# A four-block vision tower: the order of the products behind the attention probabilities

## The diff under test

The probabilities are applied first: for each image `weigh` forms, for every head, z = (normed image, transposed) times (probabilities, transposed), features on partitions and queries in columns, in fp32; ScalarE copies z out of PSUM in six pieces; `project` then multiplies z by the output weight `wz`, nine fp32 products that accumulate in one bank. The splits of the output weight and of the image into high and low parts are gone. A copy of the normed image with its halves swapped, made by two DMAs, serves the heads with swapped queries, and products with keys beyond the causal limit are left out where a half allows it; the mask and the score blocks are laid out for that. The projection of image k is done in step k + 2, its addition to `h` in step k + 3. The `wte` table comes in three pieces per step over three accumulators; its sum, mean and `fix` are worked out in steps 18 to 23, and `fix` is added to a few images per step from then on. The splits of feed-forward 0's weights are done in steps 4 to 8 by ScalarE, GpSimd and VectorE. The centred layer-norm row stays in PSUM. Taps of the second run of four images are spread over the first two steps.

```diff
+HK = H // 2
+ZT = 3 * HK
+XBUFS = 4
...
-NACC = 2
+NACC = 3
...
-        w3 = sb("w3", [L, 3, GW], F32R)
+        wz = sb("wz", [L, ZT, D])
...
-        xn = [sb(f"xn{q}", [L, 2 * L]) for q in range(2)]
-        xs_hi = [sb(f"xs_hi{q}", [L, 2, L], F32R) for q in range(2)]
-        xs_lo = [sb(f"xs_lo{q}", [L, 2, L], F32R) for q in range(2)]
+        xn = [sb(f"xn{i}", [L, 2 * L]) for i in range(XBUFS)]
+        xsw = [sb(f"xsw{i}", [L, D]) for i in range(XBUFS)]
         xt = [sb(f"xt{q}", [L, 2, L]) for q in range(2)]
         ys = sb("ys", [L, H, L])
...
+        LATE, EARLY = slice(64, 128), slice(0, 64)
+
+        UNITS = ((0, 0, slice(0, 4), 0), (1, 1, slice(6, 10), 1), (2, 2, slice(12, 16), 4),
+                 (3, 0, slice(4, 6), 2), (4, 1, slice(10, 12), 3), (5, 2, slice(16, 18), 5))
+        PIECES = 3
+        WTE_DONE = (WPIECE - NACC + PIECES - 1) // PIECES
+        SUM_AT = WTE_DONE + 2
+        AVG_AT = SUM_AT + NACC
+        FIX_AT = AVG_AT + 1
+        ADD_AT = FIX_AT + 1
+        ADD_RUN = 4
+        FF_AT = 6
...
+            sp.dma_start(wz[:], io["w_z"]).then_inc(wz_in, 16)
+            for k in range(B):
+                i = k % XBUFS
+                sp.wait_ge(xn_ready, 2 * k + 1)
+                sp.dma_start(xsw[i][0:64], xn[i][64:128, 0:D]).then_inc(xsw_in[i], 16)
+                sp.dma_start(xsw[i][64:128], xn[i][0:64, 0:D]).then_inc(xsw_in[i], 16)
+                if k == 1:
+                    sp.dma_start(wte_tail[:], io["wte"][VOCAB - WTAIL:VOCAB, :]).then_inc(tail_in, 16)
+                    sp.dma_start(keep["b2"][:], io["ffn0_b2"].to_broadcast([L, D])).then_inc(ff_in, 16)
+                    load_feed_forward(sp, io, keep, "ffn0", ff_in)
...
             for k in range(B):
...
+                q = k % 2
+                for n in range(NACC + PIECES * k, min(NACC + PIECES * (k + 1), WPIECE)):
+                    wte_piece(n)
+                if k + 2 < B:
+                    rstd_1(k + 2, q)
+                if k + 1 < B:
+                    scale_1(k + 1, 1 - q)
+                if k + 2 < B:
+                    rstd_2(k + 2, q)
+                normalise(k, q)
+                feed_forward_low(k)
...
-                nc.vector.scalar_tensor_tensor(ytmp[:], y_ps[:, 0:D], mv1[:, q, 0:1], ln_g[:], ALU.subtract,
-                                               ALU.mult).then_inc(y_bank_free, 1)
-                dve.wait_ge(y_bank_free, k + 1)
-                nc.vector.scalar_tensor_tensor(ypre[:], ytmp[:], rstd1[:, q:q + 1], ln_b[:], ALU.mult,
+                nc.vector.scalar_tensor_tensor(y_ps[:, 0:D], y_ps[:, 0:D], mv1[:, q, 0:1], ln_g[:], ALU.subtract,
+                                               ALU.mult).then_inc(y_centred, 1)
+                dve.wait_ge(y_centred, k + 1)
+                nc.vector.scalar_tensor_tensor(ypre[:], y_ps[:, 0:D], rstd1[:, q:q + 1], ln_b[:], ALU.mult,
...
-            def low_part(k, q):
...
-            def step(k, q, ahead2, ahead1, back1, back2):
+            def sum_tiles(i):
+
+                lo, hi = ((0, 2 * HK), (2 * HK, ZT))[i]
+                dve.wait_ge(wz_in, 16)
+                nc.vector.tensor_reduce(wz_sum[:, i, :], wz[:, lo:hi, :].rearrange("p t d -> p d t"), AX.X,
+                                        ALU.add).then_inc(wz_summed, 1)
+
+            def sum_wte(a):
+                dve.wait_ge(wte_in[a], 16 * len(range(a, WPIECE, NACC)))
+                nc.vector.tensor_reduce(wte_sum[:, a, :], wte_acc[:, a].rearrange("p (r d) -> p d r", r=WR), AX.X,
+                                        ALU.add).then_inc(wte_summed, 1)
+
...
+            def add_fix(lo, hi):
+                dve.wait_ge(h_added, hi)
+                nc.vector.tensor_tensor(h[:, lo:hi, :], h[:, lo:hi, :], fix[:, None, :].to_broadcast([L, hi - lo, D]),
+                                        ALU.add).then_inc(h_fixed, 1)
+
+            def step(k, q):
                 run, part = (k + 2) // QUAD + 2, (k + 2) % QUAD
-                if back2:
-                    add_to_h(k - 2)
+                if k >= 3:
+                    add_to_h(k - 3)
                 for j in range(3):
-                    if run <= NQUAD:
+                    if j == 1 and k == AVG_AT + 1:
+                        take_avg()
+                    if j == 1 and k == FIX_AT + 1:
+                        take_fix()
+                    if k == 1:
+                        convolve(2, 6 + 2 * j, 8 + 2 * j)
+                    elif k > 1 and run <= NQUAD:
                         convolve(run, 3 * part + j, 3 * part + j + 1)
                     row_max(k, q, j)
-                if ahead1:
-                    low_part(k + 1, 1 - q)
-                if ahead2:
+                    if k == 0:
+                        convolve(2, 2 * j, 2 * j + 2)
+                if k + 2 < B:
                     ln1_a(k + 2, q)
-                if ahead1:
+                if k + 1 < B:
                     scale_0(k + 1, 1 - q)
-                if ahead2:
+                if k + 2 < B:
                     ln1_b(k + 2, q)
                     ln2_a(k + 2, q)
                     ln2_b(k + 2, q)
                 inverse_sum(k, q)
+                if k in (3, 4):
+                    sum_tiles(k - 3)
+                if SUM_AT <= k < SUM_AT + NACC:
+                    sum_wte(k - SUM_AT)
+                if k >= ADD_AT and fixed_in(k)[0] < fixed_in(k)[1]:
+                    add_fix(*fixed_in(k))
+                if k == FF_AT:
+                    dve.wait_ge(ff_hi, 2)
+                    nc.vector.tensor_tensor(w1[64:128, W1_ENDS, :], raw1[64:128, 1, :], f32(w1[64:128, W1_ENDS, :]),
+                                            ALU.subtract).then_inc(ff_lo, 1)
...
+            for k in range(B):
+                step(k, k % 2)
+            for k in range(B - 3, B):
+                add_to_h(k)
+                add_fix(k, k + 1)
...
-            def take_g(k, q, j):
...
+            def take_z(k):
+
+                for i, b, tiles, _ in UNITS:
+                    n = (tiles.stop - tiles.start) * L
+                    act.wait_ge(z_in_bank, 6 * k + i + 1)
+                    nc.scalar.activation(z[:, tiles, :].rearrange("p t l -> p (t l)"), ring[b][:, 0:n],
+                                         ACT.Copy).then_inc(bank_free[b], 1)
...
-            def step(k, q, ahead2, ahead1, back1):
-                if back1:
+            def feed_forward_high(k):
+                if k == FF_AT - 2:
+                    act.wait_ge(ff_in, 16 * (FF_LOADS + 1))
+                    nc.scalar.activation(w1[:, W1_HI, :], raw1[:, 0, :], ACT.Copy).then_inc(ff_hi, 1)
+                if k == FF_AT - 1:
+                    nc.scalar.activation(w1[:, W1_ENDS, :], raw1[:, 1, :], ACT.Copy).then_inc(ff_hi, 1)
+                if k in (FF_AT, FF_AT + 1):
+                    c = slice(0, 3) if k == FF_AT else slice(3, HJ)
+                    nc.scalar.activation(w2[:, c, 0, :], raw2[:, c], ACT.Copy).then_inc(ff_hi, 1)
+
+            def step(k, q):
+                if k > 0:
                     take_probs_t(k - 1)
-                exps(k, q, 0)
-                if ahead1:
+                if k + 1 < B:
                     take_xt(k + 1, 1 - q)
-                exps(k, q, 1)
-                for j in range(5):
-                    take_g(k, q, j)
-                    if j == 1:
-                        exps(k, q, 2)
-                    if ahead2 and j == 2:
-                        relu(k + 2)
-                if ahead2:
-                    high_part(k + 2, q)
+                for j in range(3):
+                    exps(k, q, j)
+                if k + 2 < B:
+                    relu(k + 2)
+                if k > 0:
+                    take_z(k - 1)
+                if k + 2 < B:
+                    normed(k + 2, q)
+                feed_forward_high(k)
...
-            def value_products(k, q, used):
...
-            def attend(k, q):
...
-            def step(k, q, ahead2, ahead1):
-                b0, b1, b2 = (2 * k - 1, 3 * k - 1, 3 * k - 1) if k > 0 else (0, 0, 0)
-                n = 1 if k > 0 else 0
+            def weigh(k):
+
+                x, xs = xn[k % XBUFS], xsw[k % XBUFS]
+                pe.wait_ge(xsw_in[k % XBUFS], 32 * (k // XBUFS + 1))
+
+                def unit(i):
+                    _, b, tiles, _ = UNITS[i]
+                    wait_bank(b)
+                    used[b] += 1
+                    n = tiles.stop - tiles.start
+                    return ring[b][:, 0:n * L].rearrange("p (t l) -> p t l", t=n)
+
+                def whole(plain, swapped, heads):
+                    a, b = unit(plain), unit(swapped)
+                    nc.tensor.matmul(a[:, :, LATE], x[:, 0:L], probs_t[:, 0, heads, LATE], start=True, stop=True)
+                    nc.tensor.matmul(b[:, :, LATE], xs[:, 0:L], probs_t[:, 1, heads, EARLY], start=True, stop=True)
+                    nc.tensor.matmul(a[:, :, EARLY], x[EARLY, 0:L], probs_t[EARLY, 0, heads, EARLY], start=True,
```

(190 more changed lines are left out.)

219 lines of the change are left out of this document (67 added, 152 removed).

## The program it belongs to

```python
def token_mixer(x):                    # x [32, 128, 192, 1]
    h = depthwise_conv7(x) ; y = h @ pw_w.T + pw_b
    y = (y - mean) * rsqrt(var + 1e-6) * ln_g + ln_b
    return relu(y)

def _L0_attn_ref(x, e, p, ln_w, W_qk, W_o, wte):
    xn = _layernorm(x, ln_w)
    avg_wte = jnp.mean(wte, axis=0)                      # wte [50257, 192]
    Q = xn[:, None, :, :] * W_qk[None, :, None, :]       # 12 heads, each 192 wide
    attn = jnp.einsum('bhse,bhte->bhst', Q, Q) / math.sqrt(eb)
    attn = jax.nn.softmax(jnp.where(causal, attn, -jnp.inf), axis=-1)
    Vv = xn[:, None, :, :] - avg_wte
    out = jnp.einsum('bhst,bhte->bhse', attn, Vv)
    out = out * N_reg[None, None, :, None]               # 1 / (position + 1)
    out = out.transpose(0, 2, 1, 3).reshape(xb, sb, H * eb)
    return out @ W_o.T                                   # W_o [192, 2304]

h = token_mixer(x)
h = h + _L0_attn_ref(layernorm(h), ...)                  # the mixing phase
h = h + _L0_ffn_ref(layernorm(h), ...)                   # feed-forward 0
h = h + _L1_attn_ref(layernorm(h), ...)
h = h + _L1_ffn_ref(layernorm(h), ...)                   # feed-forward 1
```

## Baseline

| | before |
|---|---|
| median of 3 runs | 1046.53 us (1046.15 to 1050.63) |
| profiled execution, its own time | 1044.87 us |
| its span | 1043.1 us |
| TensorE busy in the span | 958.4 us (92%) |
| VectorE busy | 793.7 us (76%) |
| ScalarE busy | 593.0 us (57%) |
| GpSimd busy | 356.7 us (34%) |

### One profiled run, no edit

The page is one execution under the profiler, slowest core; times in us unless marked ns, Lnnn a source line. Parts: engine busy times, 40 slices in busy tenths (PEclk is TensorE's granted clock), DMA queues, the critical chain, the costliest instruction groups (busy, mean ns, idle before and its releaser), DMA issues. The chain is left out here.

```text
span 1043.1 us, 23968 instructions
## 1 busy us (share of the span) xinstructions
PE 958.4 (92%) x9250; PEld 839.1 (80%) x9250; DVE 793.7 (76%) x2215; ACT 593.0 (57%) x1823; POOL 356.7 (34%) x279
## 2 busy tenths in 40 slices
PE   2699999999999999999975899996999999789998
PEld 1488788788788787887755899995888888689997
DVE  7888888888888888766796866664777777478784
ACT  2575665666566575576534466362656666356563
POOL 2355655655655654544443222212111120011110
PEclk9899999999999999999996999997999999989999
DMA  7964564564464461000008200002000000000000
GB/s 182 232 125 82 102 122 86 98 122 89 95 123 88 95 122 31 1 2 2 1 1 184 78 1 2 1 5 56 3 3 2 3 3 2 2 8 31 24 31 31
DMA packets 24875, 59.18 MB, mean 57 GB/s; under 512 B 3398, under 2 KB 16315, under 8 KB 24508
## 3 DMA queue, kind: packets, MB, share of 16 engines
q0 software_dynamic: 7056, 38.54, 19.5%
q1 hardware_dynamic: 17708, 19.12, 7.5%
HBM read 54.21 MB, written 3.15 MB: 55 GB/s over the span
## 5 line engine op out<-in xcount | busy, mean ns | idle before, releaser
L501 ACT ACTIVATE probs<-s_ps,nmax 128x128 f32<-128x128 f32 x384 | 141.4, 437 | 7.9 <-DVE nmax L361 7.7
L312 DVE SCALAR_TENSOR_TENSOR conv<-x_pad,taps,conv 96x512 f32<-96x512 f32 (+1 forms) x108 | 124.0, 1166 | 5.3 <-ACT conv L516 5.2
L1090 ACT ACTIVATE gf_f<-hid_ps_f,b 128x256 f32<-128x256 f32 x192 | 79.5, 465 | 81.0 <-PE hid_ps_f L1173 81.0
L495 ACT ACTIVATE probs_t<-ring 128x512 f32<-128x512 f32 x96 | 50.4, 598 | 116.1 <-PE ring L617 116.1
L253 POOL TENSOR_TENSOR rstd<-mv,nhalf 128x1 f32<-128x1 f32 x32 | 60.7, 1898 | 146.5 <-DVE mv L321 146.5
L361 DVE CUSTOM_DVE_ANT_0 s_ps<-s_ps,mask 128x128 f32<-128x128 f32 x384 | 98.6, 316 | 13.7 <-PE s_ps L591 13.7
L501 ACT ACTIVATION_READ_ACCUMULATOR probs<-s_ps,nmax 128x1 f32 x384 | 106.8, 278 | 0.0
L876 POOL TENSOR_TENSOR rstd_f<-mv_f,nhalf 128x2 f32<-128x2 f32 x32 | 32.4, 1012 | 214.8 <-DVE mv_f L919 214.8
L267 POOL TENSOR_TENSOR probs<-probs,rinv 128x1536 f32<-128x1536 f32 x32 | 88.5, 2766 | 48.1 <-DVE rinv L369 48.1
L937 DVE TENSOR_TENSOR gl_f<-gf_f,gh_f 128x512 fp32r<-128x512 f32 x96 | 66.1, 696 | 34.3 <-ACT gh_f L1095 33.1
L1484 ACT ACTIVATE probs_t_a<-bank_a 128x384 f32<-128x384 f32 x128 | 55.6, 490 | 62.4 <-PE bank_a L1545 62.4
(11 more groups left out here) (197 smaller groups left out, 2634.1 us busy)
## 6 DMA issues: line engine op xcount, KB each, us to landing
wte_acc<-in_wte POOLq DMA_DIRECT2D x49, 768.0 KB, 9.8
cls_a<-in_a SPq DMA_DIRECT2D x10, 576.0 KB, 11.3
out<-h SPq DMA_DIRECT2D x16, 192.0 KB, 2.0
x_pad<-in_x SPq DMA_DIRECT2D x2, 1152.0 KB, 22.7
g<-in_w_o SPq DMA_DIRECT2D x1, 1152.0 KB, 8.4
g<-in_w_o SPq DMA_DIRECT2D x2, 576.0 KB, 12.5
raw<-in_ffn_w SPq DMA_DIRECT2D x2, 576.0 KB, 9.1
x_pad<-in_x SPq DMA_DIRECT2D x4, 192.0 KB, 3.1
```

The costliest lines, as they stand in the source:

```text
L312: nc.vector.scalar_tensor_tensor(dst, x_pad[:, c, first:last, t:t + L], taps[:, c, t:t + 1], dst, ALU.mult, ALU.add).then_inc(conv_step, 1)
L501: ins = nc.scalar.activation(probs[:, q, i, :], s_ps[:, j, L * (i % HG):L * (i % HG) + L], ACT.Exp, bias=nmax[:, q, i:i + 1], scale=-1.0, ...
L1090: ins = nc.scalar.activation(gf[:, c, :], hid_ps[i][:, T2 * (c % 2):T2 * (c % 2) + T2], ACT.Gelu, bias=b1[:, c:c + 1])
```

## Timing with the edit

Run time went up by 1.8%.

The changed kernel takes 1063.39 us (median of 4 runs, 1059.99 to 1069.11) against 1046.34 us before (4 runs, 1044.44 to 1050.63): 1.0175 times as long, 95% interval 1.0151 to 1.0199. The profiled execution took 1059.99 us, its span is 1058.2 us, 15.1 us more than before. It is the fastest of the four; the other three show a mean granted clock of 0.966 to 0.972 against its 0.975.

The account below looks back on a forecast made before the run. The prediction took VectorE, through a loop of 14 to 15.5 us a step, to bound the kernel; 24 us from steps with taps, 16 us from six later steps and some 24 us elsewhere made 64 us, so 982 us, range 945 to 1,020.

Parts of the forecast that it names:

- the nine projection products cost 3.1 us: TensorE, each mixing step: nine fp32 products of 192 columns at about 0.35 us each, 3.1 us, replacing the attention product.
- the forecast gain on TensorE, 3.4 us a step: Mixing step: value and attention products go, projection and weighing come; TensorE alone would save 3.4 us, 109 us in all.
- the weighing 3.4 us: TensorE, each mixing step: some 1,920 columns after pairing, at the rate of the fp32 products of 192 columns, 3.4 us.
- VectorE will not let it: Mixing steps: VectorE's own 13.4 us of work, before short waits on GpSimd and ScalarE, keeps TensorE's saving from showing fully.
- the change takes 0.4 us and perhaps 1 us more off VectorE: VectorE's step: 0.4 us of work goes, perhaps 1 us more if ypre, now reading PSUM, gets shorter.
- The loop that was named for the bound: Steps with taps: row maxima, taps, ypre, copies of z, weighing and scores form a loop of 14 to 15.5 us.
- the 64 us that were to be gained: Whole kernel: 24 us from 24 steps with taps, 16 us from six after them, some 24 us elsewhere.
- Some 24 us: Gain from weight splits before the first step, correction after the last, feed-forward's splits, and later steps without table transfers.
- The rival that was given: Mixing steps: three table transfers instead of two lengthen taps and loop beyond 16 us, near 1,055 us; slower given 0.05.

## Looking back

### Why the prediction was wrong

**The main cause.** The change does not make TensorE's step shorter, and TensorE sets the step (one image of the mixing phase). The removed work was 5.86 us of value products (fp32r, five products of 2,304 columns) and 4.04 us of attention products; what came in its place is a projection of 18 fp32 products, 5.86 us, and a weighing of 4.44 us. With 0.08 us elsewhere, the step grew from 15.56 to 16.05 us with TensorE 98.5% busy in both kernels; over the 30 steps between the second and the last image's scores that is 14.7 us, and the profiled span grew by 15.1. With three of the 18 projection products left out the step fell by 0.98 us, their time, and the kernel took 1031.0 us, less than the 1046 us before.

**The step that failed: "the nine projection products cost 3.1 us".** There are 18, not the nine that the prediction and the description of the change give: 12 heads of 192 features are 2,304 rows of the output weight, 18 tiles of 128. The rate was about right (forecast 0.35 us each, measured 0.326). The term was half of what it should have been, 3.1 us against 5.86; with 5.86 in its place the forecast gain on TensorE, 3.4 us a step, shrinks to 0.6, and the next term turns that into a loss of 0.4. The diff had the number: three times half of 12 heads, and tiles up to 18 in its list of copies.

**The second term, "the weighing 3.4 us", was too small as well;** it measured 4.44 us. It was worked out from columns at the rate of wide products. In the trace a product of 256 columns against all 128 keys takes 0.43 to 0.52 us from one start to the next. Two products of 64 keys each, side by side, take 0.63 us for the pair (255.19 to 255.82 in one step), where the column time of one product, 0.44 us, had been counted for both: one after the other they would take 0.86 us at 0.43 each, so this pairing saves about a quarter. Two products of 64 output features each, side by side, take 0.49 us for the pair (255.82 to 256.31), close to what one such product was counted at. The pieces for two heads (products of 128 columns) take 1.53 us, more than half of the 2.91 us of the pieces for four heads. Of the 1.0 us by which the weighing was undercounted, the pairs of 64 keys make 0.4 us (0.63 and 0.42 us where 0.44 and 0.22 had been counted), a wait of 0.24 us for a copy is a second part, and the rest is spread over the other products.

**"VectorE will not let it" was right, but did not get to act.** In the kernel before, with two of five value products left out, TensorE got 2.3 us a step and the kernel took 1043.75 us, 0.9983 of before with an interval that holds 1: VectorE's loop stood at 15.48 us, right behind TensorE's 15.56. (Between 200 and 300 us VectorE waited there for no result of TensorE.) The forecast that the change takes 0.4 us and perhaps 1 us more off VectorE was right in size: with nine projection products the step in which VectorE binds was 14.03 us, 1.45 us below 15.48. `ypre` fell from 1.60 to 0.42 us, and the subtraction of the low part, 0.42 us, is gone. The loop that was named for the bound, through copies, weighing and scores, was not it: in those steps VectorE waited for no scores, only 1.5 us a step on GpSimd and ScalarE. In the changed kernel this gain turned into a wait: VectorE's row maxima wait 1.5 us a step for scores.

**With the count that was forecast, the time would have come into the range, in part by luck.** Nine products in the projection gave 1004.9 us, inside the range that was given (945 to 1,020) and 23 us above the forecast of 982. VectorE was then the bound, as forecast. But the parts were off: of the 64 us that were to be gained, 40 in the steps and 24 around them, the trace of that run shows 29 us between the second and the last image's scores and 11 us elsewhere, 8 of these behind the last scores, where three shortened projections stand.

**"Some 24 us" for the ends was wrong too.** Outside the steps the change gained 0.84 us up to the second image's scores, 0.27 us from the last scores to feed-forward 0's first hidden product and 2.51 us from there on, 3.6 us in all, and 3.7 us were given back when the mean and the correction moved from behind the last step into two steps of a full TensorE. At the start, less work stands before the second image's scores, but they hardly come earlier: GpSimd, which scales that image's features for them, first waits for table transfers to land, 12.0 us in the changed kernel and 14.7 us already in the kernel before. There, value products filled part of TensorE's time; now it idles 15.6 us in one stretch. With no table transfers in the first step the second image's scores came 6 us earlier and the median was 1058.9 us. At the end, the projection runs one step later than the attention product did. Behind the last scores now stand three projections and two weighings, 17.6 and 8.9 us, where one set of value products, two attention products, the mean and the correction stood; moving the mean and the correction away only pays for that (41.1 us from the last scores to feed-forward 0's first hidden product, 41.4 before).

**The rival that was given, table transfers that lengthen the taps, did not happen.** Three transfers a step instead of two left the taps shorter: 1,234 against 1,456 ns from 100 to 260 us, where the transfers run in both kernels. So a slower kernel came, as that rival had it (1,055 us), but not by its way.

**What the precision costs.** The projection takes 1.70 ns per column (5.86 us over 18 x 192 columns), an fp32r product of the kernel before 0.46 ns (0.234 us for 512 columns, from one start to the next): a factor of 3.7. So one order was exchanged for another of nearly the same cost: five fp32r products over 2,304 columns are 11,520 columns, 18 fp32 products over 192 columns are 3,456, which at a factor of 3.7 count like some 12,800, and both took 5.86 us (the first with 0.23 us of a wait in it). The Trainium skill, "FP8 and Floating Point Precision", section "TensorE Precision Notes", says that true FP32 is four passes through the array; the trace agrees with 3.7 times an fp32r product, if that one is a single pass, which no run here shows.

### What to carry to other kernels

Before a reordering of products is costed by the rate of a neighbouring row, count its instructions from the loops of the diff: heads times features over 128, once for every tile; and compare at the measured cost per column, 3.7 times as much for an fp32 product as for each fp32r part in this trace. When the busiest engine's list is 98% full, ask first whether its own sum falls, by the distance between starts; only then who is next, since the next bound may lie a tenth of a microsecond behind, as VectorE's did in the kernel before. Work that is moved from a phase's ends into its steps costs its full time when it lands on the engine that sets the step.

### What the runs showed of the hardware

A VectorE instruction with one of its two tensors in PSUM (the memory that matmuls write) took 0.42 us beside a GpSimd instruction; with both tensors in SBUF (the working memory of all engines) it took 1.59 us beside the same one, nearly four times as long. In the kernel before with two of its five value products left out (as in the kernel before itself) VectorE's `ypre` reads two SBUF tensors; timelines of VectorE and of GpSimd:

```profile
232.45 0.42 DVE L325 SCALAR_TENSOR_TENSOR ytmp<-y_ps,mv,ln_g 128x192 f32<-128x192 f32 x1 [0.46 <-POOL rstd L253]
232.90 1.59 DVE L328 SCALAR_TENSOR_TENSOR ypre<-ytmp,rstd,ln_b 128x192 f32<-128x192 f32 x1
...
236.41 0.42 DVE L343 SCALAR_TENSOR_TENSOR hc<-h,mv,ln_w 128x192 f32<-128x192 f32 x1 [0.66 <-POOL rstd L257]
...
237.36 3.20 DVE L312 SCALAR_TENSOR_TENSOR conv<-x_pad,taps,conv 96x512 f32<-96x512 f32 x1
...
241.44 0.74 DVE L312 SCALAR_TENSOR_TENSOR conv<-x_pad,taps,conv 96x512 f32<-96x512 f32 x1
```

```profile
232.39 1.89 POOL L261 TENSOR_TENSOR ys_half<-xt,wqk 128x1024 f32<-128x1024 f32 x1
...
237.26 2.75 POOL L267 TENSOR_TENSOR probs<-probs,rinv 128x1536 f32<-128x1536 f32 x1 [0.88 <-DVE rinv L369]
```

and in the changed kernel, where it reads PSUM, the same two engines:

```profile
237.17 0.42 DVE L344 SCALAR_TENSOR_TENSOR ypre<-y_ps,rstd,ln_b 128x192 f32<-128x192 f32 x1
```

```profile
236.65 1.89 POOL L267 TENSOR_TENSOR ys_half<-xt,wqk 128x1024 f32<-128x1024 f32 x1
```

`ypre` ends in the first case about when GpSimd's `ys_half` does, near 234.4 us, and a tap, which also reads two SBUF tensors, takes 3.20 us when it starts beside GpSimd's `probs`, where a later one takes 0.74. In the second case `ypre` takes 0.42 us in the middle of the same GpSimd instruction. The first timeline holds two controls: `ytmp`, which reads PSUM, takes 0.42 us beside `ys_half`, and `hc`, which reads two SBUF tensors, takes 0.42 us at 236.41, when GpSimd idles. The Trainium skill, "SBUF — State Buffer", section "Who interferes with whom", says that a VectorE instruction with two SBUF inputs contends with a GpSimd instruction that reads SBUF, and that one with at most one SBUF input, outside the two-port performance modes, does not; both halves agree with these rows, 1.59 us for `ypre` and 3.20 us for the tap against 0.42 and 0.74 us.
